# A recommender model kernel: weight high parts read back through TensorE, layer 3 moved under the next layer 0, feature pairs regrouped by half chunks

## What was changed

**Weight low parts.** For pieces 0 to 13 TensorE multiplies the high part by an identity (`hi_back`, two matmuls of 512 columns for each piece) into two PSUM banks, and DVE subtracts from there, in two instructions of 512 columns. A bank is used again once DVE has read it. Pieces 14 and 15 are still subtracted from SBUF, in instructions of 256 columns. The identity in reduced form (`ident_r`) lies in `xl`, which is free by then.

**Half chunks.** `dots` lies on other partitions for the second half, `pair_scratch` has a block for each half, and SP writes and reads back each half when its products are there: twice as many transfers, half as many bytes in each, with runs of 256 bytes in the read where there were 512.

**Layers 2 to 4.** Layer 2 is done in two column halves in every chunk. The second `turn2`, layer 3 and layer 4 of a chunk stand inside layer 0 of the next. Layer 3 has `w3` as the weights and `y2T` as the moving side, eight matmuls of 128 columns, its bias and relu are ACT's; layer 4 is two matmuls with one output row, and the output is one row of 128 values, written as one run of 512 bytes.

**Order.** The indices are computed in three parts, 13 columns first. The order of weight pieces, lots and bottom layers is new on PE, ACT and DVE, with `hi_back` between them; the parts of layer 0 that need only `bot_out` are spread out (`bot_parts`), and those of chunk 0 stand behind the dot products of its second half.

```diff
+        def back_bank(n, x):
+            return acc[x] if n < UPPER else turned[x]
...
+            for c in range(CHUNKS):
+                for h in range(HALVES):
+                    scratch_out(c, h)
+                    pairs_back(c, h)
...
-                sp.dma_start(out[c * P:(c + 1) * P, :], y4[:, 1:2]).then_inc(s_out, 16)
+                sp.dma_start(flat(out, c * P, [[P, 1], [1, P]]), y4[:]).then_inc(s_out, 16)
...
+            indices(0, lambda t: t[:, 0, 0:GATHERS])
+            indices(1, lambda t: t[:, 0, GATHERS:])
+            indices(2, lambda t: t[:, 1:, :])
...
             def weight_lo(n):
 
                 raw_, hi, lo = pieces[n]
-                dve.wait_ge(s_wh, n + 1)
-                nc.vector.tensor_tensor(lo, raw_, hi.bitcast(F32), ALU.subtract).then_inc(s_wl, 1)
+                for x in range(2):
+                    if n < BACK:
+                        cols = slice(x * NB, (x + 1) * NB)
+                        dve.wait_ge(s_wb, 2 * n + x + 1)
+                        ins = nc.vector.tensor_tensor(lo[:, cols], raw_[:, cols], back_bank(n, x), ALU.subtract)
+                    else:
+                        dve.wait_ge(s_wh, n + 1)
+                        for at in range(x * NB, (x + 1) * NB, LO_COLS):
+                            cols = slice(at, at + LO_COLS)
+                            ins = nc.vector.tensor_tensor(lo[:, cols], raw_[:, cols], hi[:, cols].bitcast(F32),
+                                                          ALU.subtract)
+                    ins.then_inc(s_wl, 1)
...
+            def hi_back(n):
...
+                pe.wait_ge(s_wh, n + 1)
+                for x in range(2):
+                    after(pe, s_wl, 2 * (n - 1) + x + 1)
+                    nc.tensor.matmul(back_bank(n, x), ident_r, pieces[n][1][:, x * NB:(x + 1) * NB],
+                                     start=True, stop=True).then_inc(s_wb, 1)
...
-                for k in range(T2 // P):
-                    pe.wait_ge(s_y2, 2 * c + k // 2 + 1)
-                    ins = nc.tensor.matmul(layer3_bank(c)[:, 0:T3], y2T[:, k, :], w3[:, k, :],
-                                           start=(k == 0), stop=(k == T2 // P - 1))
-                ins.then_inc(s_l[3], 1)
+                def block_of(m, ks):
+                    for k in ks:
+                        pe.wait_ge(s_y2, 2 * c + k // 2 + 1)
+                        ins = nc.tensor.matmul(layer3_block(c, m), w3[:, k, m * P:(m + 1) * P], y2T[:, k, :],
+                                               start=(k == 0), stop=(k == T2 // P - 1))
...
+            def layer4(c):
+
+                for m in range(T3 // P):
+                    pe.wait_ge(s_y3, 2 * c + m + 1)
+                    ins = nc.tensor.matmul(turned[1][0:1, 0:P], w4[:, m:m + 1], y3T[:, m, :],
+                                           start=(m == 0), stop=(m == T3 // P - 1))
+                ins.then_inc(s_l4, 1)
```

More of the change, by code:

```diff
@@ L781, in chunk @@
                 turn(0, c, 0)
+                if c > 0:
+                    layer4(c - 1)
                 layer0(c, 1, 2, end=True)
+                if c > 0 and not end:
+                    turn_lot(c + 1, 0, 0)
+                layer1(c, 0, 0, hi_ready(0, c, 0))
+                layer1(c, 0, 1)
+                turn(0, c, 1)
+                layer1(c, 0, 2)
                 if not end:
                     turn_lot(c + 1, 0, 1)
-                upper(1, 0, 0, hi_ready(0, c, 0))
-                upper(1, 0, 1)
@@ L809, in chunk @@
[L809 to L816 removed]
+                layer1(c, 1, 4)
+                if not end:
                     turn_lot(c + 1, 1, 1)
[L818 to L819 removed]
+                layer1(c, 1, 5)
+                if not end:
```

472 lines of the change are left out of this document (251 added, 221 removed).

## What the kernel has to compute

```python
bot_out = _mlp(dense_x, [bw0, bw1, bw2], [bb0, bb1, bb2])      # 13 -> 512 -> 256 -> 128, relu
gathered = jnp.stack([emb[t][sparse_x[:, t]] for t in range(26)], axis=1)
features = jnp.concatenate([bot_out[:, None, :], gathered], axis=1)   # 27 x 128 per sample
Z = jnp.einsum('bnd,bmd->bnm', features, features)
interact = Z[:, LI, LJ]                                        # 351 pairs i > j
x = jnp.concatenate([bot_out, interact], axis=1)               # 479
return _mlp(x, [tw0, tw1, tw2, tw3, tw4], [tb0, ...])          # 1024, 1024, 512, 256, 1, relu
```

## Baseline

| | us |
|---|---|
| median of 3 runs (lowest to highest) | 201.32 (199.91 to 203.97) |
| the profiled execution, own time | 198.74 |
| its span in the trace | 196.9 |
| PE busy in the span | 160.8 (82%) |
| POOL busy | 104.4 (53%) |
| DVE busy | 76.2 (39%) |
| ACT busy | 63.0 (32%) |

### One profiled run, no edit

One profiled execution on the slowest core, in us unless ns is written; L12 is line 12 of the kernel. 1 busy time (PEld: TensorE's weight loads), 2 busy tenths in 40 slices (PEclk: granted clock), 3 DMA queues, 4 the chain that ended last, 5 costly groups with the idle time before them and its releaser, 6 DMA issues.

```text
span 196.9 us, 3841 instructions
## 1 busy us (share of the span) xinstructions
PE 160.8 (82%) x1676; PEld 117.2 (60%) x1676; DVE 76.2 (39%) x134; ACT 63.0 (32%) x96; POOL 104.4 (53%) x112
## 2 busy tenths in 40 slices
PE   2999789362399997987999979699997989999920
PEld 1334367241278776664886756488875856888810
DVE  3040699557526034412622332156144325214120
ACT  0653885638402241413132332322153221102100
POOL 4777878777877777777777777777100000000000
PEclk9999979965569999999999999999999999999985
DMA  3999996226383222263442226336100320000000
GB/s 127 337 372 359 390 314 244 55 45 114 92 341 85 53 57 53 57 128 93 46 55 57 54 54 111 103 53 48 35 3 0 47 66 0 0 0 3 0 0 0
DMA packets 8916, 19.95 MB, mean 101 GB/s; under 512 B 3138, under 2 KB 4670, under 8 KB 8664
## 3 DMA queue, kind: packets, MB, share of 16 engines
q1 hardware_dynamic: 5428, 12.88, 20.3%
q0 software_dynamic: 3328, 6.82, 17.5%
q10 hardware_dynamic: 144, 0.00, 0.0%
HBM read 18.26 MB, written 1.44 MB: 100 GB/s over the span
## 4 chain that ended last, share of the span: by engine, by line
PE 53%; POOL 13%; DMA 12%; DVE 6%; issue 6%; ACT 3%; SPq 2%; DVEq 0%; ACTq 0%
POOL rows L327 13%; PE acc L626 13%; PE acc L630 12%; PE acc L627 12%; PE feat L620 6%; DMA pair_scratch<-dots 6%; PE feat L606 4%; PE turned L689 4%; DMA pairs<-pair_scratch 4%; ACT featT L351 2%; DVE featT L472 2%; DMA rows<-in_emb,index 1%; DVE dots L487 1%; DVE dots L486 1%; PE acc L725 1%
## 5 line engine op out<-in xcount | busy, mean ns | idle before, releaser
L327 POOL DMA_INDIRECT rows<-in_emb,index x104 | 103.2, 992 | 33.3 <-issue 31.1
L351 ACT COPY featT<-feat 128x512 f32<-128x512 f32 x16 | 17.1, 1068 | 33.7 <-PE feat L606 33.7
L626 PE MATMUL acc<-w1h,y_split 128*128 128x512 f32 x64 | 27.3, 426 | 0.0
L630 PE MATMUL acc<-w1h,y_split 128*128 128x512 f32 x64 | 25.5, 398 | 0.0
L627 PE MATMUL acc<-w1l,y_split 128*128 128x512 f32 x64 | 25.0, 390 | 0.0
L606 PE MATMUL feat<-ident,rows 128*128 128x128 f32 x104 | 17.1, 286 | 8.4 <-DMA rows<-in_emb,index 8.2
L606 PEld LDWEIGHTS feat<-ident,rows 128*128 128x128 f32 x104 | 12.7, 144 | 14.3 <-DMA rows<-in_emb,index 10.1
L364 ACT ACTIVATE y_split<-turned 128x512 fp32r<-128x512 f32 x16 | 9.7, 603 | 35.5 <-PE turned L689 35.5
L518 DVE SCALAR_TENSOR_TENSOR y_split<-turned,y_split 128x512 fp32r<-128x512 f32 x16 | 11.1, 692 | 24.4 <-ACT y_split L364 24.4
L472 DVE COPY featT<-feat 128x512 f32<-128x512 f32 (+1 forms) x16 | 11.6, 726 | 21.2 <-PE feat L606 21.2
L626 PE MATMUL acc<-w0h,xh 117*128 117x512 f32 (+1 forms) x24 | 11.5, 481 | 7.4 <-ACT xh L370 7.2
(11 more groups left out here) (88 smaller groups left out, 212.2 us busy)
## 6 DMA issues: line engine op xcount, KB each, us to landing
w1r<-in_w SPq DMA_DIRECT2D x8, 512.0 KB, 14.6
w2r<-in_w SPq DMA_DIRECT2D x4, 512.0 KB, 7.3
rows<-in_emb,index POOLq DMA_INDIRECT x104, 3.8
w0r<-in_w_pairs SPq DMA_DIRECT2D x3, 512.0 KB, 8.3
top<-in_top_rows SPq DMA_DIRECT2D x1, 1024.0 KB, 6.7
pair_scratch<-dots SPq DMA_DIRECT2D x4, 208.0 KB, 3.4
pair_scratch<-dots SPq DMA_DIRECT2D x4, 143.0 KB
v<-in_bw SPq DMA_DIRECT2D x1, 512.0 KB, 3.6
```

The costliest lines, as they stand in the source:

```text
L327: pool.indirect_dma_start(rows[:, i, :], None, table, bass.IndirectOffsetOnAxis(ap=index[:, c, i:i + 1], axis=0)).then_inc(s_gather[LOTS * ...
L351: nc.scalar.copy(*lot_out(h, j)).then_inc(s_fa, 1)
L626: nc.tensor.matmul(dst, ah, wh, start=first, stop=False)
L630: return nc.tensor.matmul(dst, al, wh, start=False, stop=end)
```

## Measured

The kernel now needs 6.5% less time.

The changed kernel takes 187.49 us (median of 4 executions, 187.16 to 188.37) where the kernel before takes 202.15 beside it; the ratio is 0.9353 with a 95% interval of 0.9272 to 0.9434. Measured once more beside the last experiments it is 0.9332 (0.927 to 0.9393). The profiled execution takes 187.24 us, its span is 185.4. The marks in all tables are those of the profiled execution, which for e1 (189.07 us), e4 (192.49) and e7 (186.74) was over 1.5% slower than the fastest of its kernel.

The account below looks back on a forecast made before the run. Bounds: POOL's gathers first, TensorE and the pairs by turns, then last layers and a slow output. First stage and chunk 0 -8.8, chunk 1 -2.1, chunk 2 -0.4, last chunk +2.1, output -4.1, together -13.3: 186.5 us, range 181 to 191.5.

Parts of the forecast that it names:

- Gathers: POOL, first stage: without subtractions from two SBUF operands stretches go; 26th gather starts near 35.0, 52nd at 67.5.
- the rival that the stretches stay: POOL: PSUM subtractions still hold gathers; the 52nd lands at 75.4, 4.9 later, total 191.4 us; chance 0.10.
- Layer 0 can then start near 49.5 to 52: TensorE, chunk 0: layer 0 starts then, after dot products starting at 41.3 (full clock) to 43.9 (half clock).
- mark(1): Start of the last product's last matmul in chunk 1's layer 0 first half; forecast 84.5, a gain of 8.8.
- behind that gather stand ... 74.3: Chunk 1 waits for the 52nd gather, landing at 70.5; turned tile, turn, products and dot products then end at 74.3.
- hand-over bound: First stage, TensorE behind DVE: six hand-overs cost 0.5 more each, layer 0 at 55, total 190.5 us; chance 0.12.
- Marks apart: Chunks 1 and 2: 34.6 us from the first mark to the second, then 1.1 less to the third.
- The way of the pairs: From DVE's last copy to the third `xh`: 8.1 us instead of 8.91, since each scratch write has half its bytes.
- The floor of 34.5: Chunk 1: TensorE's own work takes at most 34.5 us from mark to mark, close to the forecast 34.6.
- The rival of short runs: Pairs' read-back: 256-byte runs land in 6.6 to 8.3 instead of about 2.0; total 205 to 212 us; chance 0.04.
- Last chunk: End of the kernel: third mark to layer 1 5.2 us, layer 1 to the last value 22.5, value at 180.3.
- Output: Last transfer: one run instead of 128 lands in 2.5 us instead of 6.6, span ending 0.8 later; gain 4.1.

Follow-up runs that it names:

- e1: Changed kernel with hi_back only for pieces 0 to 9, low parts of pieces 10 to 13 subtracted from SBUF in 256 columns; 186.36 us, ratio 0.926.
- e4: Changed kernel with second turn2 and layers 3 and 4 of each chunk again before the next chunk's layer 0; 192.83 us, no ratio given.
- e7: Changed kernel with chunk 0's last two lots turned before hi_back(9), copied ahead of high parts, and hi_back only for 12 pieces; 184.3 us, ratio 0.910.
- e12: Changed kernel, unchanged, measured again beside other runs; 188.71 us, ratio 0.933.
- e2: Changed kernel without any hi_back, all low parts subtracted in SBUF in instructions of 256 columns; 187.32 us, ratio 0.931.
- e11: Built on e7: bot parts of chunks 2 and 3 behind the dot products, hi_back to piece 10, two w2 low parts later; 183.4 us, ratio 0.910.
- e9: Changed kernel with twelve repeated dot products added in chunk 0's first half; 185.75 us, one execution, no ratio.
- e3: Changed kernel with whole chunks again: one scratch write of each kind and one read-back per chunk; 195.0 us, ratio 0.970.
- e8: As e7, but hi_back stops after piece 8; 187.17 us, ratio 0.927.
- e5: Changed kernel with the output meant as 128 runs of 4 bytes, but the transfer still went out as one run; 188.69 us, ratio 0.935.
- e10: Changed kernel with output values at every second place of the tile, so written as 128 runs of 4 bytes; 193.85 us, ratio 0.962.
- e6: Kernel before, with each low part subtracted in four SBUF instructions of 256 columns instead of one of 1024; 199.06 us, ratio 0.987.

## Afterwards

### Why the prediction was right or wrong

**Gathers: right.** The 26th starts at 35.58 (35.0 forecast) and the 52nd at 68.30 (67.5). The subtractions out of PSUM lie over gathers of 0.95 (37.68 and 38.08 above), so the rival that the stretches stay falls. The 0.3 from the index operations is nil: the first gather starts at 4.01 as before at 4.02.

**"Layer 0 can then start near 49.5 to 52": wrong, and with it mark(1).** It starts at 55.58, and mark(1) is 89.82 instead of 84.5. The dot products did start where the forecast had them (42.28, between 41.3 and 43.9). From the middle of the forecast, 50.75, to 55.58 are 4.8 us: some 1.9 are the stop, which no row of before shows; 2.8 are what still stands ahead of layer 0 when the first `xh` is ready (52.76): `hi_back` and bot parts at half clock, behind waits of 0.45 and 0.49 for DVE. I had counted that they come ahead, at full clock. With layer 0 there TensorE asks for the 52nd gather at 75.62, 4 us after it landed. So "behind that gather stand ... 74.3" didn't apply: chunk 0 followed TensorE. The rival called hand-over bound (layer 0 at 55, mark(1) 4 later, a chance of 0.12) has this result, but not by its own way: it put six hand-overs ahead of the dot products and named their start after 44 as its sign. They start at 42.28, and the waits for DVE behind them are 0.45 and 0.49. The forecast stayed near by luck, since other terms erred the other way. Its own limit for mark(1) was 90: the profiled execution has 89.82, the repeat e12 90.60. e1 and e2 show that what stands ahead of layer 0 makes it late, e7 and e11 that another order mends it, and e9 goes without the stop.

**Marks apart: the first near, the second mis-sized.** 34.18 for 34.6, and 31.98 for 33.5. The way of the pairs is 7.3 and 7.1 instead of 8.1: the scratch write was to gain at most 0.7, and with half its bytes it lands in a median of 2.3 instead of 3.4. Against that, the stretch from mark(1) to the end of the dot products (114.59) is 24.8 instead of 24.4, so the first sum is better than its terms. In the last interval the path is another: the dot products take 1.27 each instead of 1.80 and 2.21, TensorE doesn't idle at all, and it is its own work, not the pairs, that sets the 31.98. The floor of 34.5 that I gave for that work was too high: TensorE is busy for 33.15 of the 34.18. The rival of short runs falls: with 256-byte runs and half the bytes the way is 7.1 to 7.3 us, against 8.9 before and 9.6 in e3. The rule on transfers under 512 bytes (the Trainium skill, DMA: Bandwidth & Descriptors, Specifications) shows here at most in the 4-byte output.

**Last chunk: right.** Mark(3) to layer 1 is 5.28 (5.2), layer 1 to the value 22.66 (22.5).

**Output: mechanism right, size wrong.** 1.48 from the value to the end of the span, where 3.3 were forecast (2.5 to land and 0.8). The nearest rows were transfers with many runs; their 2.0 to 3.4 were taken as a middle and were an upper bound.

Summed against the forecast span of 183.6: first stage and chunk 0 +5.3, chunk 1 -0.4, chunk 2 -1.5, last chunk +0.2, output -1.8, together +1.8, which is 185.4. The offset from the profiled execution to the median was 0.25 instead of 1.1 (half of 1.3% would have been 1.3).

Taken out one at a time, the parts of the change are worth 6 to 7.5 us (half chunks), 5 us (the output in one run), between 0.8 and 6 (layers 3 and 4 within the next layer 0) and nothing that can be measured (high parts through TensorE).

### What to carry to other kernels

A cure for one engine's delay must be priced on the engine that carries it out, at the place in its queue where it stands: here the PSUM route gave POOL 2.6 us, of which TensorE could use 1.1, and put work ahead of layer 0; taking it out changed nothing. But work that is taken away ahead of a wait can come back as half clock behind it: in e1, e2 and e8 TensorE idled 2 to 4 us instead and then needed 0.43 us for a matmul of 0.23. Write a small result as one run from one partition: 128 runs of 4 bytes cost 5 us at the end of a kernel. And where tiny matmuls come by the hundred, look for a stop that waits for nothing and count the instructions ahead of it: here it was gone with larger work moved behind them (e11), and with work added ahead (e9).

### What the hardware showed that I had not expected

- TensorE stopped for 1.0 to 1.9 us at its 343rd matmul in nine traces (after, e1, e3, e4, e5, e7, e8, e10, e12), and went on 2.2 to 2.8 us after a 16 KB packet of an instruction queue started; it did not stop in e2, e9 and e11, in which the matmul comes 4 us or more after the packet.
- The same 128 dot product matmuls take 1.80 to 2.45 us in chunks 1 and 2, while gathers run, and 1.27 in chunk 3, when none run any more; in the kernel before 1.80 to 1.82 and 1.27. Why, no run here shows.
- A 512-byte write in one run was done at most 1.45 us after its issue; 128 runs of 4 bytes took 6.1 from one partition, 6.6 to 8.3 from 128. The Trainium skill (DMA: Bandwidth & Descriptors, Anatomy of one DMA) has about 2.0 for the fixed part, for transfers issued by GpSimd; this one, issued by SyncE, is below it.
- A gather takes 0.94 us undisturbed. Under one SBUF subtraction of 1024 columns it took up to 1.93; under four of 256 columns in a row mostly 1.04 to 1.24 (e6, once 1.68); under eight once 2.17 (e2) and once 2.62 (e8).
